# One core, 8x512 tokens through a conditioned attention and gated-MLP block: the MLP's quantised activations transposed by a DMA instead of TensorE and ScalarE

## The chip, the cores and the metric

The kernel runs on one NeuronCore of a Trainium2 chip. The metric is the device time of one execution in microseconds (us); the kernel before takes 729.02 us (median of 3 runs, 727.66 to 732.62).

## What is computed

The input x has 8 sequences of 512 tokens with 256 channels, float32. Each sequence goes through two residual steps; cut to the core:

```python
y = einsum('bnh,boh->bno', x, W[ids]) + b[ids]          # per-sequence linear
q, k, v = silu(y@Wq), silu(y@Wk), y@Wv                  # 16 heads of 16, rotary cos/sin on q and k
out = ((q k^T) * causal_mask) v;  out = (out@Wo) * sigmoid(y@G1@G2)
x = x + layernorm(out)

ctx  = causal_ema(x);  gated = x * sigmoid([x, ctx]@Wg + bg)
mod  = 0.5 + sigmoid(gelu(x@Wn1 + bn1)@Wn2 + bn2)       # 8 time constants
temporal = sum_d blend_d * causal_ema(gated * mod_d, tau_d)
z = layernorm((gelu(x@Wsoma) * sigmoid(temporal@Wtemp + btemp))@Wout)

# MLP: activations rounded to 255 levels per token, weights to {-1, 0, 1}
h = silu(q8(z)@w_gate) * (q8(z)@w_up)                   # 1024 wide
x = x + q8(h)@w_down
```

The change concerns the last line: q8(h), 1024 wide, has to be turned before it can be multiplied by w_down, because the contraction runs over TensorE's partitions.

## The kernel before, in words

The 4096 tokens are 32 chunks (c, 128 tokens, one token per partition), two chunks to a unit (u, 16 of them), four chunks to a sequence. The work is cut into 25 kinds of jobs on TensorE (PE), 24 on ScalarE (ACT), 23 on VectorE (DVE), 9 on GpSimd (POOL) and 10 on SyncE (SP, which issues nearly every DMA). Each job is a small function, and each engine goes through its jobs in an order that is written out in tables: a head, a period that is repeated with k from 2 to 12 (11 times, one unit each), and a tail. An entry ("dn", 2, -7) is job dn for chunk 2k-7; the tables thus set how many units a stage runs behind another. An engine does its jobs strictly in that order: a job whose input is late holds up all that stand behind it. SP's order holds for DMAs too: a DMA that waits for a semaphore keeps the next ones from being issued.

TensorE's results go to seven PSUM banks used in turn (RING = 7). A job's bank is the one that the seventh bank-taker before it used, so a job waits not only for its inputs but until that older job's result has been taken out by ACT or DVE (emptied). Job e takes four banks, gu four, gate and proj two, the others one.

The MLP's stages for a chunk, in order, with their engines:
- zc, zn (DVE): layer norm of wout's result (zc, line 1097, takes it out of PSUM) and rounding; ztr (PE) and zq (ACT) turn it.
- gu (PE): gate and up product, four banks; fh (ACT): silu; fs, fr (DVE): the product HP and its largest value per token.
- hm (POOL), two passes over 128x1024: scale, add a large constant, then subtract it and write bfloat16 into HM. There is one HM.
- htr (PE, line 703): eight 128x128 transposes of HM, four into each of two PSUM banks. hq (ACT, line 896): two copies 128x512 from those banks into HQ, of which there are two (chunk mod 2).
- dn (PE, line 712): eight matmuls of HQ's blocks with w_down; fin (DVE) scales and adds to the residual; st (SP) stores.

The stages around it that matter below: the gated signal is turned (gtr on PE, g on ACT) and goes through DRAM to be laid out over partitions anew: gw (SP, line 397) writes 128 KB to g_rows, gr (SP, line 403) reads it back four times over, 512 KB, into B4; b4 (DVE) multiplies it by blend weights in place; ema (PE) runs the moving averages on it. wout, bn2, zc are the layer norm's product, statistics and first pass; ctx is a scan on DVE; rq and rk apply the rotary tables; e and o are attention's scores and outputs; em (DVE) masks the scores; sm (ACT) is a gelu, for which ScalarE's table is loaded.

Of the kernel before, what the change touches and what calls it, by code (L numbers as in the profile page):

```python
# [29 lines left out]
for _n, _w in (("ident", 128), ("mask", 128), ("diff", 32), ("low", 32), ("sub", 4), ("ncol", 4), ("tail", 1), ("pexp", 512)):  # L30
# [8 lines left out]
    ("cond", 0), ("cond", 1), ("proj", 0), ("proj", 1), ("ktr", 0), ("qtr", 0), ("ktr", 1), ("qtr", 1), ("e", 0), ("low", 0),  # L39
    ("proj", 2), ("o", 0), ("low", 1), ("e", 1), ("gate", 0), ("proj", 3), ("o", 1), ("wo", 0), ("qtr", 2), ("wo", 1), ("ktr", 2),  # L40
    ("wsum", 0), ("wsum", 1), ("xtr", 0), ("xtr", 1), ("cond", 2), ("qtr", 3), ("h1", 0), ("e", 2), ("ktr", 3), ("soma", 0), ("wg", 0),
    ("gate", 1), ("o", 2), ("mod", 0), ("e", 3), ("gtr", 0), ("gtr", 1), ("proj", 4), ("wo", 2), ("o", 3), ("u", 0), ("wo", 3),
    ("low", 2), ("proj", 5), ("wsum", 2), ("xtr", 2), ("xtr", 3), ("qtr", 4), ("ktr", 4), ("soma", 1), ("gate", 2), ("e", 4),
    ("h1", 1), ("ema", 0), ("wg", 1),
# [8 lines left out]
PE_TAIL = (
    ("ktr", 2, -5), ("ztr", 2, -11), ("cond", 1, -2), ("qtr", 2, -5), ("gu", 2, -12), ("mod", 1, -4), ("o", 2, -6), ("ema", 2, -9),
    ("gtr", 2, -8), ("e", 2, -5), ("htr", 2, -13), ("proj", 2, -4), ("wo", 2, -6), ("gu", 2, -11), ("gtr", 2, -7), ("ttr", 1, -5),
    ("dn", 2, -13), ("o", 2, -5), ("low", 1, -2), ("u", 1, -4), ("wo", 2, -5), ("temp", 1, -5), ("htr", 2, -12), ("proj", 2, -3),
    ("xtr", 2, -6), ("wout", 2, -10), ("ktr", 2, -4), ("xtr", 2, -5), ("wout", 2, -9), ("qtr", 2, -4), ("soma", 1, -3), ("ema", 2, -8),
    ("gate", 1, -2), ("e", 2, -4), ("wg", 1, -3), ("dn", 2, -12), ("ztr", 2, -10), ("h1", 1, -3), ("ktr", 2, -3), ("ztr", 2, -9),
    ("cond", 1, -1), ("qtr", 2, -3), ("gu", 2, -10), ("mod", 1, -3), ("o", 2, -4), ("ema", 2, -7), ("gtr", 2, -6), ("e", 2, -3),
    ("htr", 2, -11), ("proj", 2, -2), ("wo", 2, -4), ("gu", 2, -9), ("gtr", 2, -5), ("ttr", 1, -4), ("dn", 2, -11), ("o", 2, -3),  # L60
    ("low", 1, -1), ("u", 1, -3), ("wo", 2, -3), ("temp", 1, -4), ("htr", 2, -10), ("proj", 2, -1), ("xtr", 2, -4), ("wout", 2, -8),
    ("ktr", 2, -2), ("xtr", 2, -3), ("wout", 2, -7), ("qtr", 2, -2), ("soma", 1, -2), ("ema", 2, -6), ("gate", 1, -1), ("e", 2, -2),
# [4 lines left out]
    ("ztr", 2, -6), ("h1", 1, -1), ("ztr", 2, -5), ("gu", 2, -6), ("mod", 1, -1), ("ema", 2, -3), ("gtr", 2, -2), ("htr", 2, -7),
    ("gu", 2, -5), ("gtr", 2, -1), ("ttr", 1, -2), ("dn", 2, -7), ("u", 1, -1), ("temp", 1, -2), ("htr", 2, -6), ("wout", 2, -4),
    ("wout", 2, -3), ("ema", 2, -2), ("dn", 2, -6), ("ztr", 2, -4), ("ztr", 2, -3), ("gu", 2, -4), ("ema", 2, -1), ("htr", 2, -5),
    ("gu", 2, -3), ("ttr", 1, -1), ("dn", 2, -5), ("temp", 1, -1), ("htr", 2, -4), ("wout", 2, -2), ("wout", 2, -1), ("dn", 2, -4),  # L70
# [1246 lines left out]
```

## Time and profile before

| | us |
|---|---|
| median of 3 runs | 729.02 (727.66 to 732.62) |
| the profiled execution's own time | 731.56 |
| its span | 729.2 |
| TensorE busy | 658.9 (90%) |
| VectorE busy | 552.8 (76%) |
| ScalarE busy | 331.3 (45%) |
| GpSimd busy | 300.3 (41%) |

The profile is of one execution. 2.4 us of its time lie around the span. Busy is the time in which an instruction of the engine ran; TensorE's matmuls are pipelined, so its busy time is not the time at its peak. The granted clock of TensorE was 0.963 of full speed on average over the span.

### The profile page before, as it was taken

The page shows a single profiled execution, that of the slowest core. Times are in us where ns is not written, and L with a number is a line of the kernel's source. Part 1 is how long each engine was busy: PE and PEld are TensorE (multiplying, and loading weights), DVE is VectorE, ACT ScalarE, POOL GpSimd, SP SyncE. Part 2 cuts the span into 40 slices and gives each one's busy share as a digit, 9 for nine tenths or more (in the row PEclk, how much of TensorE's full clock was granted, in tenths as well). Part 3 has the DMA queues.
Part 4 walks back from the last instruction along what each step waited for, and adds up shares of the span by engine and source line. Part 5 has one row for each costly group of instructions (what it writes and reads, how often), then busy time and mean ns, then how long its engine had stood idle before and what let it go on. Part 6 is the DMA issues. An engine that isn't in the chain of part 4 may idle for free.

```text
span 729.2 us, 15543 instructions
## 1 busy us (share of the span) xinstructions
PE 658.9 (90%) x5993; PEld 489.8 (67%) x6022; DVE 552.8 (76%) x1068; ACT 331.3 (45%) x694; POOL 300.3 (41%) x313
## 2 busy tenths in 40 slices
...
DMA packets 43244, 45.00 MB, mean 62 GB/s; under 512 B 23459, under 2 KB 36003, under 8 KB 42531
## 3 DMA queue, kind: packets, MB, share of 16 engines
q1 hardware_dynamic: 42884, 43.46, 20.5%
...
q14 instruction: 24, 0.20, 0.1%
...
## 4 chain that ended last, share of the span: by engine, by line
PE 76%; issue 8%; DMA 7%; DVE 4%; POOL 3%; ACT 2%; SPq 1%; POOLq 0%; ACTq 0%; DVEq 0%
PE ps L469 67%; PE ps L472 7%; DMA B<-g_rows 4%; DMA g_rows<-G 2%; PE ps L708 2%; DVE B L915 1%; POOL KP L1170 1%; DVE WGT L921 1%; POOL B L1170 1%; DMA XT<-xT 1%; DVE HP L918 1%; DVE CT L1045 1%; DVE FH L924 0%; ACT L738 0%; POOL X L1170 0%
## 5 line engine op out<-in xcount | busy, mean ns | idle before, releaser
L1170 POOL TENSOR_TENSOR KP<-TH,CS 128x512 f32<-128x512 f32 x32 | 48.8, 1527 | 263.6 <-ACT TH L738 263.6
L915 DVE TENSOR_TENSOR B<-B,BLGS 128x1024 f32<-128x1024 f32 x64 | 89.8, 1444 | 17.3 <-DMA B<-g_rows 17.3
L469 PE MATMUL ps<-WQ,YT 128*128 128x512 f32 (+1 forms) x256 | 91.7, 502 | 0.0
L915 DVE TENSOR_TENSOR EB<-ps,C 128x512 f32<-128x512 f32 x128 | 79.3, 682 | 8.7 <-PE ps L469 8.7
L915 DVE TENSOR_TENSOR HP<-FH,ps 128x512 f32<-128x512 f32 x64 | 42.4, 685 | 54.6 <-ACT FH L738 54.6
L469 PE MATMUL ps<-X1T,W 128*128 128x256 f32 x320 | 80.6, 383 | 1.4 <-DVE CT L1045 1.3
L469 PEld LDWEIGHTS ps<-WQ,YT 128*128 128x128 f32 x256 | 47.4, 194 | 34.6 <-issue 31.7
L469 PEld LDWEIGHTS ps<-X1T,W 128*128 128x128 f32 x320 | 57.5, 191 | 8.1 <-DVE CT L1045 2.2
L469 PE MATMUL ps<-FW,ZQ 128*128 128x512 bf16 x227 | 56.5, 391 | 2.3 <-ACT ZQ L738 0.9
L1217 POOL TENSOR_SCALAR HP<-HP,FT 128x1024 f32<-128x1024 f32 x32 | 41.2, 1287 | 35.1 <-DVE FT L918 35.1
L469 PE MATMUL ps<-QT,KT 32*128 32x128 f32 x1024 | 39.4, 292 | 14.1 <-issue 13.4
L738 ACT ACTIVATE WGT<-ps,HB 128x256 f32<-128x256 f32 x32 | 13.5, 472 | 83.2 <-PE ps L469 83.2
L738 ACT ACT_TABLE_LOAD x38 | 48.8, 1283 | 2.3 <-PEq L1311 1.6
L469 PEld LDWEIGHTS ps<-QT,KT 32*128 32x128 f32 x1024 | 33.5, 194 | 23.6 <-issue 22.6
L738 ACT ACTIVATE FH<-ps,AM 128x512 f32<-128x512 f32 x64 | 42.4, 686 | 13.5 <-PE ps L469 12.6
L738 ACT ACTIVATE TH<-ps 128x512 f32<-128x512 f32 x32 | 19.0, 598 | 61.9 <-PE ps L469 61.9
L469 PEld LDWEIGHTS ps<-FW,ZQ 128*128 128x128 bf16 x256 | 25.4, 101 | 27.5 <-issue 3.3
L469 PE MATMUL ps<-B,ML 128*32 128x256 f32 x512 | 34.8, 390 | 7.6 <-DVE B L915 7.4
L469 PE MATMUL ps<-XT,CW 128*128 128x256 f32 x128 | 34.7, 421 | 7.5 <-DMA XT<-xT 7.5
L1170 POOL TENSOR_TENSOR OG<-OG,B 128x256 f32<-128x256 f32 x32 | 29.6, 926 | 28.6 <-DVE OG L918 28.6
L924 DVE TENSOR_REDUCE FT<-HP 128x1 f32<-128x1024 f32 x32 | 39.0, 1220 | 2.0 <-DVE X L921 0.5
L1220 POOL TENSOR_SCALAR HM<-HP 128x1024 bf16<-128x1024 f32 x32 | 37.7, 1177 | 2.8
...
## 6 DMA issues: line engine op xcount, KB each, us to landing
...
X<-x SPq DMA_DIRECT2D x32, 128.0 KB, 4.9
g_rows<-G SPq DMA_DIRECT2D x32, 128.0 KB
out<-X SPq DMA_DIRECT2D x32, 128.0 KB, 6.0
...
```

Of the source, the lines that this page charges most:

```text
L469: return e0.matmul(o, l, r, start=start, stop=stop, skip_group_check=True)
L472: return e0.transpose(o, i, ident)
L708: m = e0.transpose(half(bank(f"t{n}", c))[:, i * P:(i + 1) * P], HM[:, n * 512 + i * P:n * 512 + (i + 1) * P], IDB[:, :])
L738: return e0.activation(o, i, f, bias=bias, scale=scale)
L915: return e0.tensor_tensor(o, x, y, op)
L918: return e0.tensor_scalar(o, x, s1, None, op0) if op1 is None else e0.tensor_scalar(o, x, s1, s2, op0, op1)
L921: return e0.scalar_tensor_tensor(o, x, s, y, op0, op1)
L924: return e0.tensor_reduce(o, x, AX, op, apply_absolute_value=absolute)
L1045: e0.tensor_tensor_scan(CT[:, h, tok], ALC[:, 0:1].to_broadcast([P, CH]), X1T[:, k, h, tok], CT[:, h, CH - 1:CH] if i else 0.0, ALU.mult, ...
L1170: return e0.tensor_tensor(o, x, y, op)
L1217: e0.tensor_scalar(HP[:, s, :], HP[:, s, :], FT[:, s, 2:3], MAGIC, ALU.mult, ALU.add).then_inc(g["hx"], 1)
L1220: e0.tensor_scalar(HM[:, :], HP[:, s, :], -MAGIC, 1.0, ALU.add, ALU.mult).then_inc(g["hm"], 1)
```

## The change

The transposes of HM and the copies behind them go away. A new SP job, hq, transposes HM into HQ with one DMA from SBUF to SBUF per chunk, 32 in all. dn waits for that DMA's semaphore; hm's second pass waits for it too, since it writes the only HM (before, it waited for htr). HQ keeps its size and its two buffers.

```diff
-        HQ = sb("HQ", [P, 2, 1024], bf16)
+        HQ = sb("HQ", [P, 2, 8, P], bf16)
...
+            def hq(c):
+                s = c % 2
+                e.wait_ge(g["hm"], c + 1)
+                e.wait_ge(t["dn"], c - 1)
+                e0.dma_start_transpose(HQ[:, s, :, :], HM[:, :]).then_inc(d[f"hq{s}"], 16)
...
-            def htr(c):
-                e.wait_ge(g["hm"], c + 1)
-                for n in range(2):
-                    e.wait_ge(*emptied(f"t{n}", c))
-                    for i in range(4):
-                        m = e0.transpose(half(bank(f"t{n}", c))[:, i * P:(i + 1) * P], HM[:, n * 512 + i * P:n * 512 + (i + 1) * P], IDB[:, :])
-
-                    m.then_inc(t["htr"], 1)
...
             def dn(c):
-                e.wait_ge(a["hq"], 2 * c + 2)
+                e.wait_ge(d[f"hq{c % 2}"], 16 * (c // 2 + 1))
...
-                    m = mm(bank("dn", c)[:, 0:256], HQ[:, c % 2, i * P:(i + 1) * P], wdn[:, i, :], i == 0, i == 7)
+                    m = mm(bank("dn", c)[:, 0:256], HQ[:, c % 2, i, :], wdn[:, i, :], i == 0, i == 7)
...
-            def hq(c):
-                for n in range(2):
-                    e.wait_ge(t["htr"], 2 * c + n + 1)
-                    e.wait_ge(t["dn"], c - 1)
-
-                    af(HQ[:, c % 2, n * 512:(n + 1) * 512], half(bank(f"t{n}", c))[:, 0:512], ACT.Copy).then_inc(a["hq"], 1)
...
                 e.wait_ge(g["hx"], c + 1)
-                e.wait_ge(t["htr"], 2 * c)
+                e.wait_ge(d["hq0"], 16 * ((c + 1) // 2))
+                e.wait_ge(d["hq1"], 16 * (c // 2))
                 e0.tensor_scalar(HM[:, :], HP[:, s, :], -MAGIC, 1.0, ALU.add, ALU.mult).then_inc(g["hm"], 1)
```

With htr the two bank-takers t0 and t1 leave the ring. All fifteen order tables are new; a few entries of SP's period:

```diff
-    ("gw", 2, -2), ("xin", 2, 2), ("mw", 1, -1), ("load", 1, 2), ("ffw", 1, 2), ("ubl", 1, -1), ("gr", 2, -2), ("st", 2, -10),
-    ("mr", 1, -1), ("uw", 1, 0), ("xin", 2, 3), ("gw", 2, -1), ("st", 2, -9), ("gr", 2, -1),
+    ("gr", 2, -3), ("ffw", 1, 1), ("xin", 2, 1), ("st", 2, -10), ("uw", 1, -1), ("xin", 2, 2), ("hq", 2, -7), ("st", 2, -9),
+    ("mw", 1, -1), ("ubl", 1, -1), ("load", 1, 2), ("gw", 2, -2), ("gr", 2, -2), ("mr", 1, -1), ("gw", 2, -1), ("hq", 2, -6),
```

What that does to the instructions is shown at three places.

TensorE, in the second half of a period: wo (W,OT), temp (TT,W), then htr (IDB,HM) and the projection of the next chunk (WQ,YT). Before:

```order
L469 MATMUL ps<-W,OT 128x256 x2
L469 MATMUL ps<-TT,W 128x256 x4
L708 MATMUL ps<-IDB,HM 128x128 x8
L469 MATMUL ps<-WQ,YT 128x512 x2
L469 MATMUL ps<-WQ,YT 128x256 x2
L472 MATMUL ps<-C,X 128x128 x2
```

and in the changed kernel:

```order
L475 MATMUL ps<-W,OT 128x256 x2
L475 MATMUL ps<-TT,W 128x256 x4
L475 MATMUL ps<-WQ,YT 128x512 x2
L475 MATMUL ps<-WQ,YT 128x256 x2
L478 MATMUL ps<-C,X 128x128 x2
L478 MATMUL ps<-C,KP 128x128 x4
```

The eight transposes are gone; the jobs around them follow each other directly.

VectorE, at the end of a period: b4, bn2 (BN_STATS, BN_AGGR), zc of the even chunk (first ZN row), the scan ctx (CT), rq (QP) and zc of the odd chunk (ZN with ps1). Before:

```order
L915 TENSOR_TENSOR B4<-B4,BLGS 128x1024 x2
L1092 BN_STATS BN2<-ps5 128x6
L1092 BN_STATS BN2<-ps1 128x6
L1095 BN_AGGR MV2<-BN2 128x2 x2
L921 SCALAR_TENSOR_TENSOR ZN<-ps5,MV2,B 128x256
L1045 SCALAR_TENSOR_TENSOR CT<-ALC,X1T 128x256 x2
L915 TENSOR_TENSOR QP<-TH,CS 128x512
L921 SCALAR_TENSOR_TENSOR ZN<-ps1,MV2,B 128x256
```

and in the changed kernel:

```order
L905 TENSOR_TENSOR B4<-B4,BLGS 128x1024 x2
L1082 BN_STATS BN2<-ps6 128x6
L1082 BN_STATS BN2<-ps1 128x6
L1085 BN_AGGR MV2<-BN2 128x2 x2
L911 SCALAR_TENSOR_TENSOR ZN<-ps6,MV2,B 128x256
L1035 SCALAR_TENSOR_TENSOR CT<-ALC,X1T 128x256 x2
L911 SCALAR_TENSOR_TENSOR ZN<-ps1,MV2,B 128x256
```

rq has moved from between the scan and the odd chunk's zc to behind zn.

SP, one period, from the write of the even chunk's gated rows (gw) on: gw, gr, the loads of X (xin), the stores (st), the four small reads into MODT (mr). Before:

```order
L401 DMA g_rows<-G 4x32x256
L383 DMA X<-x 128x256
L415 DMA mod_rows<-MOD 128x2x8
L409 DMA B<-g_rows 128x1x1024
L387 DMA out<-X 128x256
L423 DMA MODT<-mod_rows 32x8x2 x4
L383 DMA X<-x 128x256
L401 DMA g_rows<-G 4x32x256
L387 DMA out<-X 128x256
L409 DMA B<-g_rows 128x1x1024
```

and in the changed kernel:

```order
L399 DMA g_rows<-G 4x32x256
L407 DMA B<-g_rows 128x1x1024
L421 DMA MODT<-mod_rows 32x8x2 x4
L399 DMA g_rows<-G 4x32x256
L428 DMA_TRANSPOSE HQ<-HM 128x8x128
L407 DMA B<-g_rows 128x1x1024
L381 DMA X<-x 128x256
L385 DMA out<-X 128x256
L381 DMA X<-x 128x256
L428 DMA_TRANSPOSE HQ<-HM 128x8x128
L385 DMA out<-X 128x256
```

Two transposes join each period: one stands between the odd chunk's gw and gr, the other between a load and a store. The loads and stores that stood among gw and gr have moved behind them.

## Rows read from the trace of the kernel before

**Rows 1.** Stages: us, busy us of each engine (instructions), TensorE's clock, DMA share, GB/s.

```profile
0.00:104.00 104.00, 74.67 (x618) 54.69 (x622) 80.43 (x117) 41.85 (x80) 39.30 (x37) 0.87 0.33 114
104.00:642.00 538.00, 523.16 (x4978) 395.43 (x4998) 415.57 (x827) 259.47 (x554) 231.19 (x246) 1.00 0.20 54
642.00:729.00 87.00, 61.08 (x405) 39.71 (x405) 56.81 (x127) 29.93 (x60) 29.83 (x31) 0.85 0.16 46
```

**Rows 2.** The chain that ended last, share of the span by engine.

```profile
PE 76%; issue 8%; DMA 7%; DVE 4%; POOL 3%; ACT 2%; SPq 1%; POOLq 0%; ACTq 0%; DVEq 0%
```

**Rows 3.** Pieces of that chain, 104 to 645 us: start us, us, what.

```profile
135.72 1.31 issue
174.42 1.06 issue
...
620.88 1.00 issue
```

**Rows 4.** TensorE's timeline in one period: start us, us, instructions.

```profile
384.04 1.04 PE L469 MATMUL ps<-FW,HQ 128*128 128x256 bf16 x8
...
395.39 0.62 PE L708 MATMUL ps<-IDB,HM 128*128 128x128 bf16 x8
395.85 2.80 PE L469 MATMUL ps<-WQ,YT 128*128 128x512 f32 x8
```

**Rows 5.** Line 708 alone, by stages: TensorE's matmul and weight-load time (instructions).

```profile
163.70:642.00 478.30, 14.70 (x192) 12.32 (x192) 1.00 0.20 54
```

**Rows 6.** Groups of instructions: busy us, mean ns, idle before them.

```profile
L738 ACT ACT_TABLE_LOAD x38 | 48.8, 1283 | 2.3 <-PEq L1311 1.6
...
L738 ACT ACTIVATE HQ<-ps 128x512 bf16<-128x512 bf16 x64 | 34.8, 603 | 7.1 <-PE ps L708 7.1
```

**Rows 7.** Timeline around one gap of TensorE: three rows of VectorE, one of TensorE.

```profile
409.73 3.42 DVE L915 TENSOR_TENSOR B<-B,BLGS 128x1024 f32<-128x1024 f32 x2
...
416.84 1.53 DVE L915 TENSOR_TENSOR QP<-TH,CS 128x512 f32<-128x512 f32 x1
418.30 0.47 DVE L921 SCALAR_TENSOR_TENSOR ZN<-ps,MV,B 128x256 f32<-128x256 f32 x1
...
418.87 1.17 PE L469 MATMUL ps<-QT,KT 32*128 32x128 f32 x32 [1.00 <-issue]
```

**Rows 8.** GpSimd's timeline: hm's second pass for an even chunk.

```profile
402.89 1.04 POOL L1220 TENSOR_SCALAR HM<-HP 128x1024 bf16<-128x1024 f32 x1
```

**Rows 9.** DMA: packets, MB, share of 16 engines; issue to landing; a chain piece.

```profile
q1 hardware_dynamic: 42884, 43.46, 20.5%
...
UBL<-blend_rows SPq DMA_DIRECT2D x1, 128.0 KB, 2.5
...
639.94 9.95 DMA B<-g_rows
```

**Rows 10.** Timeline: SP's gr of both chunks, b4 of the odd chunk, ema.

```profile
398.55 0.54 SPq L409 DMA_DIRECT2D B<-g_rows  x1
...
410.50 0.53 SPq L409 DMA_DIRECT2D B<-g_rows  x1
...
385.75 2.35 DVE L915 TENSOR_TENSOR B<-B,BLGS 128x1024 f32<-128x1024 f32 x2
...
392.46 1.05 PE L469 MATMUL ps<-B,ML 128*32 128x256 f32 x16
```

**Rows 11.** Timeline of the last two chunks: hm's second passes and the last dn.

```profile
717.92 1.04 POOL L1220 TENSOR_SCALAR HM<-HP 128x1024 bf16<-128x1024 f32 x1
...
721.53 1.04 POOL L1220 TENSOR_SCALAR HM<-HP 128x1024 bf16<-128x1024 f32 x1
...
724.41 1.89 PE L469 MATMUL ps<-FW,HQ 128*128 128x256 bf16 x8 [0.75 <-ACT HQ L738]
```

**Rows 12.** A piece of the chain in the tail: the last gw.

```profile
673.49 8.08 DMA g_rows<-G
```

**Rows 13.** VectorE's timeline in the head: rq of chunk 2, with the wait before it.

```profile
35.12 0.69 DVE L915 TENSOR_TENSOR QP<-TH,CS 128x512 f32<-128x512 f32 x1 [3.19 <-ACT TH L738]
```

More of the change, by code:

```diff
@@ L38 @@
 PE_HEAD = (
[L39 to L42, printed above, removed]
@@ L43 @@
[L43 to L44 removed]
+    ("cond", 0), ("proj", 0), ("proj", 1), ("ktr", 0), ("qtr", 0), ("low", 0), ("ktr", 1), ("e", 0), ("qtr", 1), ("cond", 1), ("o", 0),
+    ("gate", 0), ("e", 1), ("wo", 0), ("o", 1), ("proj", 2), ("wo", 1), ("wsum", 0), ("proj", 3), ("low", 1), ("xtr", 0), ("qtr", 2),
+    ("qtr", 3), ("ktr", 2), ("xtr", 1), ("ktr", 3), ("wsum", 1), ("h1", 0), ("soma", 0), ("e", 2), ("cond", 2), ("wg", 0), ("mod", 0),
@@ L45 @@
+    ("o", 2), ("gate", 1), ("proj", 4), ("e", 3), ("low", 2), ("gtr", 0), ("wo", 2), ("o", 3), ("gtr", 1), ("wo", 3), ("u", 0),
+    ("proj", 5), ("ktr", 4), ("xtr", 2), ("xtr", 3), ("qtr", 4), ("wsum", 2), ("soma", 1), ("ema", 0), ("gate", 2), ("e", 4),
+    ("h1", 1), ("wg", 1),
 )
 PE_PERIOD = (
-    ("ktr", 2, 1), ("ztr", 2, -5), ("cond", 1, 1), ("qtr", 2, 1), ("gu", 2, -6), ("mod", 1, -1), ("o", 2, 0), ("ema", 2, -3),
-    ("gtr", 2, -2), ("e", 2, 1), ("htr", 2, -7), ("proj", 2, 2), ("wo", 2, 0), ("gu", 2, -5), ("gtr", 2, -1), ("ttr", 1, -2),
@@ L49 @@
-    ("dn", 2, -7), ("o", 2, 1), ("low", 1, 1), ("u", 1, -1), ("wo", 2, 1), ("temp", 1, -2), ("htr", 2, -6), ("proj", 2, 3),
-    ("wsum", 1, 1), ("xtr", 2, 0), ("wout", 2, -4), ("ktr", 2, 2), ("xtr", 2, 1), ("wout", 2, -3), ("qtr", 2, 2), ("soma", 1, 0),
-    ("ema", 2, -2), ("gate", 1, 1), ("e", 2, 2), ("wg", 1, 0), ("dn", 2, -6), ("ztr", 2, -4), ("h1", 1, 0),
+    ("ktr", 2, 1), ("qtr", 2, 1), ("cond", 1, 1), ("dn", 2, -8), ("mod", 1, -1), ("ztr", 2, -5), ("gu", 2, -6), ("o", 2, 0),
+    ("ema", 2, -3), ("e", 2, 1), ("gtr", 2, -2), ("wo", 2, 0), ("proj", 2, 2), ("gu", 2, -5), ("gtr", 2, -1), ("ttr", 1, -2),
@@ L52 @@
+    ("dn", 2, -7), ("o", 2, 1), ("u", 1, -1), ("low", 1, 1), ("wo", 2, 1), ("temp", 1, -2), ("proj", 2, 3), ("wsum", 1, 1),
+    ("xtr", 2, 0), ("ktr", 2, 2), ("wout", 2, -4), ("xtr", 2, 1), ("wout", 2, -3), ("qtr", 2, 2), ("soma", 1, 0), ("gate", 1, 1),
+    ("ema", 2, -2), ("e", 2, 2), ("wg", 1, 0), ("h1", 1, 0), ("ztr", 2, -4),
 )
 PE_TAIL = (
-    ("ktr", 2, -5), ("ztr", 2, -11), ("cond", 1, -2), ("qtr", 2, -5), ("gu", 2, -12), ("mod", 1, -4), ("o", 2, -6), ("ema", 2, -9),
-    ("gtr", 2, -8), ("e", 2, -5), ("htr", 2, -13), ("proj", 2, -4), ("wo", 2, -6), ("gu", 2, -11), ("gtr", 2, -7), ("ttr", 1, -5),
@@ L56 @@
[L56 to L59, printed above, removed]
@@ L67 @@
[L67 to L70, printed above, removed]
@@ L71 @@
-    ("ztr", 2, -2), ("ztr", 2, -1), ("gu", 2, -2), ("htr", 2, -3), ("gu", 2, -1), ("dn", 2, -3), ("htr", 2, -2), ("dn", 2, -2),
-    ("htr", 2, -1), ("dn", 2, -1),
+    ("ktr", 2, -5), ("qtr", 2, -5), ("cond", 1, -2), ("dn", 2, -14), ("mod", 1, -4), ("ztr", 2, -11), ("gu", 2, -12), ("o", 2, -6),
+    ("ema", 2, -9), ("e", 2, -5), ("gtr", 2, -8), ("wo", 2, -6), ("proj", 2, -4), ("gu", 2, -11), ("gtr", 2, -7), ("ttr", 1, -5),
+    ("dn", 2, -13), ("o", 2, -5), ("u", 1, -4), ("low", 1, -2), ("wo", 2, -5), ("temp", 1, -5), ("proj", 2, -3), ("xtr", 2, -6),
@@ new lines @@
+    ("ktr", 2, -4), ("wout", 2, -10), ("xtr", 2, -5), ("wout", 2, -9), ("qtr", 2, -4), ("soma", 1, -3), ("gate", 1, -2),
+    ("ema", 2, -8), ("e", 2, -4), ("wg", 1, -3), ("h1", 1, -3), ("ztr", 2, -10), ("ktr", 2, -3), ("qtr", 2, -3), ("cond", 1, -1),
+    ("dn", 2, -12), ("mod", 1, -3), ("ztr", 2, -9), ("gu", 2, -10), ("o", 2, -4), ("ema", 2, -7), ("e", 2, -3), ("gtr", 2, -6),
+    ("wo", 2, -4), ("proj", 2, -2), ("gu", 2, -9), ("gtr", 2, -5), ("ttr", 1, -4), ("dn", 2, -11), ("o", 2, -3), ("u", 1, -3),
@@ new lines @@
+    ("low", 1, -1), ("wo", 2, -3), ("temp", 1, -4), ("proj", 2, -1), ("xtr", 2, -4), ("ktr", 2, -2), ("wout", 2, -8), ("xtr", 2, -3),
+    ("wout", 2, -7), ("qtr", 2, -2), ("soma", 1, -2), ("gate", 1, -1), ("ema", 2, -6), ("e", 2, -2), ("wg", 1, -2), ("h1", 1, -2),
+    ("ztr", 2, -8), ("ktr", 2, -1), ("qtr", 2, -1), ("dn", 2, -10), ("mod", 1, -2), ("ztr", 2, -7), ("gu", 2, -8), ("o", 2, -2),
+    ("ema", 2, -5), ("e", 2, -1), ("gtr", 2, -4), ("wo", 2, -2), ("gu", 2, -7), ("gtr", 2, -3), ("ttr", 1, -3), ("dn", 2, -9),
@@ new lines @@
+    ("o", 2, -1), ("u", 1, -2), ("wo", 2, -1), ("temp", 1, -3), ("xtr", 2, -2), ("wout", 2, -6), ("xtr", 2, -1), ("wout", 2, -5),
+    ("soma", 1, -1), ("ema", 2, -4), ("wg", 1, -1), ("h1", 1, -1), ("ztr", 2, -6), ("dn", 2, -8), ("mod", 1, -1), ("ztr", 2, -5),
+    ("gu", 2, -6), ("ema", 2, -3), ("gtr", 2, -2), ("gu", 2, -5), ("gtr", 2, -1), ("ttr", 1, -2), ("dn", 2, -7), ("u", 1, -1),
+    ("temp", 1, -2), ("wout", 2, -4), ("wout", 2, -3), ("ema", 2, -2), ("ztr", 2, -4), ("dn", 2, -6), ("ztr", 2, -3), ("gu", 2, -4),
@@ L73 @@
+    ("ema", 2, -1), ("gu", 2, -3), ("ttr", 1, -1), ("dn", 2, -5), ("temp", 1, -1), ("wout", 2, -2), ("wout", 2, -1), ("ztr", 2, -2),
+    ("dn", 2, -4), ("ztr", 2, -1), ("gu", 2, -2), ("gu", 2, -1), ("dn", 2, -3), ("dn", 2, -2), ("dn", 2, -1),
 )
 ACT_HEAD = (
[4 rows of a table removed]
[4 rows of a table added]
 )
 ACT_PERIOD = (
[5 rows of a table removed]
[4 rows of a table added]
 )
 ACT_TAIL = (
[16 rows of a table removed]
[14 rows of a table added]
 )
 DVE_HEAD = (
-    ("rot", 0), ("rot", 1), ("rq", 0), ("rq", 1), ("em", 0), ("rq", 2), ("tab0", 0), ("em", 1), ("wred", 0), ("rq", 3), ("og", 0),
-    ("og", 1), ("on", 0), ("wred", 1), ("on", 1), ("quant", 0), ("tab1", 0), ("quant", 1), ("ctx", 0), ("em", 2), ("tab2", 0),
+    ("rot", 0), ("rot", 1), ("rq", 0), ("rq", 1), ("em", 0), ("tab0", 0), ("em", 1), ("og", 0), ("wred", 0), ("tab1", 0), ("on", 0),
@@ L170 @@
          "wg": ("wg",), "soma": ("soma",), "gtr": ("gtr",), "u": ("u",), "ema": ("ema",), "ttr": ("ttr",), "temp": ("temp",), "wout": ("wout",),
-         "ztr": ("ztr",), "gu": ("g0", "p0", "g1", "p1"), "htr": ("t0", "t1"), "dn": ("dn",)}
+         "ztr": ("ztr",), "gu": ("g0", "p0", "g1", "p1"), "dn": ("dn",)}
 RING = 7
```

30 lines of the change are left out of this document (14 added, 16 removed), and 120 rows, old and new, of tables (ACT_HEAD, ACT_PERIOD, ACT_TAIL, DVE_PERIOD).

## Prediction

> **What bounds the kernel now.** I read the stages first, then the chain that ended last, then TensorE's timeline in one period. The stages show three parts [rows 1]. From 104 to 642 us TensorE is busy 523 of 538 us at full clock, while VectorE has 77% and the others under half: this part goes at TensorE's pace. Before and after it TensorE is busy 72% and 70% at a lower clock; there chains of single steps decide. The chain agrees: 76% of it lies on TensorE [rows 2]. So one us less on TensorE is worth a us between 104 and 642 as long as nothing else becomes late, and little outside.
>
> In that middle part the chain has just one repeated hole, "issue", once a period: 13 times, the first 1.31 us, the next 1.06, the last 1.00, together 13.4 us [rows 3]. From the second to the last are 446.5 us and 11 periods: 40.6 us each.
>
> **The change, part by part.**
>
> *Transposes off TensorE.* One htr starts at 395.39 and the next job at 395.85: 0.46 us for eight transposes, 0.057 us each [rows 4]. In the middle part there are 192 of them, so 24 htr [rows 5], in a stretch without other holes: 24 x 0.46 = 11.0 us gained, and 0.5 for the one more that stands in the tail's chain. The other seven htr lie in the tail, beside waits.
>
> *Copies off ScalarE.* 64 copies of 603 ns, 34.8 us [rows 6], on an engine that is 48% busy in the middle part [rows 1]: nothing by itself.
>
> *The hole of each period.* The page calls it "issue"; I read a bank. Job e takes four banks; its second is the seventh back, that of the odd chunk's wout, and zc empties it. zc's ZN row runs from 418.30 to 418.77, and e starts at 418.87 after its 1.00 us of idle [rows 7]. Ahead of zc stands rq (QP), from 416.84. The change puts rq behind, so zc can start 418.30 - 416.84 = 1.46 us earlier. But with htr gone from between temp and wout, TensorE reaches e 0.46 us earlier, while b4 (3.42 us, to 413.15) still holds bn2 and zc back. 1.00 + 0.46 - 1.46 leaves nothing over: the hole just closes, and anything late opens it again. Bounds 0 and 13.4 us; I take two thirds, 9 us.
>
> *The DMA in place of both.* No DMA transpose is in the trace. Call L the time from its issue to its landing. Nearest rows: 128 KB in 2.5 us, and the longest common transfer, gr with 512 KB, 9.95 us [rows 9]. By packets: 42884 took 20.5% of 16 engines' 729.2 us, 55.8 ns each [rows 9]; HM is 256 KB in 256-byte pieces, 1024 pieces over 16 engines, 3.6 us. I take L = 5 us, between 2.5 and 9.95, nearer the first since it moves half of gr's bytes and touches no DRAM. In the middle part L itself is hidden: hm ends an even chunk at 403.93 [rows 8], and its dn comes one period after 384.04 [rows 4], at 424.6, over 20 us later; the tables put the odd chunk's hm and dn as far apart.
>
> The Trainium skill ("VectorE: DVE Perf Modes", section "The three transpose paths") speaks against the exchange: it gives 390 ns for a 128x128 bf16 transpose on TensorE and 1309 ns by the DMA crossbar. The trace has 57 ns where eight follow each other, and no run so far has the DMA. By that page eight would take about 10.5 us, an estimate. "Advanced Engine Details and Errata", section "X-Bar Transpose (TRN2)", of the same skill speaks for it: there such DMAs go at about 90% of a plain copy's rate.
>
> *What queues behind it.* On SP the transpose of an even chunk stands between the odd chunk's gw and gr, so gr is behind it in the queue; gr feeds b4, and behind b4 on VectorE stand fin, modv, gt (which gtr waits for) and fs. Now the odd gr goes out at 410.50 and takes 9.95, landing at about 420.5; its b4 starts one period after 385.75, at 426.3; b4 ends 4.4 us before its ema [rows 9, 10]. That is 5.8 + 4.4, some 10 us of cover, less the 2 us by which the period gets shorter: 8 us. At L = 5 it costs nothing; beyond 8 each us costs a us per period.
>
> *The tail.* Here L counts twice, since there is one HM. Before, chunk 30's HM is done at 718.96, chunk 31's second pass starts at 721.53, the last dn at 724.41 [rows 11]. Now that pass waits for chunk 30's transpose to land, takes 1.04, and dn waits for another: 718.96 + L + 1.04 + L = 720.0 + 2L. Against 724.41 that is 2L - 4.4: +5.6 us at L = 5, +0.6 at 2.5, +15.5 at 9.95. Further, the last gw already takes 8.08 us in the queue [rows 12], and a transpose now goes between it and the last gr, on the chain: between 0 and L, I take +1.5.
>
> *The head.* tab0's long reduction, which GpSimd's blend waits for, now follows em of chunk 0 and no longer rq of chunk 2, which waits 3.19 us [rows 13]. Against it the new order of ScalarE has 40 table loads instead of 38, 1.28 us each [rows 6], both in the head. Some 20 us of idle TensorE there can move by several us either way; I take -2, bounds -6 and +3.
>
> *Sum.* -11.0 - 0.5 - 9 + 5.6 + 1.5 - 2 = -15.4 us. The profiled execution took 731.56 us (729.2 of span and 2.4 around it): 716.2. The median of the runs is 729.02, which gives 713.6; I say 714.
>
> **The rivals.**
> - *Larger gain.* L at its lower bound, the hole closed in full, the head at its best: -11.0 - 0.5 - 13.4 + 0.6 - 6 = -30.3, 699 us. For it: each of these is a bound set by rows. Against: all at once.
> - *No change.* The hole stays, since b4 or the even gr comes a us later in a shorter period, and L is 7: -11.0 - 0.5 + 0 + 9.6 + 2 = 0, 729 us. For it: the hole closes with no margin at all, and TensorE's order is now followed by engines with less cover. Against: VectorE idles 23% of the middle part, so it can catch up.
> - *Slower: the transpose holds SP's queue.* Place: between the odd chunk's gw and gr. If it takes 9.95 us, as gr does, the 8 us of cover are exceeded by 2 us in each of 12 periods: +24. With the tail's 15.5 and 5 more before the last gr: -11.0 - 0.5 - 9 + 24 + 15.5 + 5 - 2 = +22, 751 us. It decides from about L = 9. This is what the page with 1309 ns per block would do. Against: its bytes are half of gr's, and its packets come to 3.6 us.
>
> **How the numbers follow.** Forecast 0.56 (its own range 703 to 722), larger gain 0.14, no change 0.18, slower 0.12. A difference under 1% (7.3 us) is about what a measurement of this kernel cannot tell from none. Faster by over 1% means below 721.7: nearly all of the forecast and the larger gain, 0.67. Within 1%: the no-change case and the forecast's upper edge, 0.20. Slower: the queue case and what of the second goes over 736, 0.13. The range of 698 to 734 leaves out the queue case and the outer parts of the larger gain and of no change, under 0.2.
>
> **What would show it.** Line 708's rows gone and the period at 38.7 to 39.5 us instead of 40.6: the first two terms. No "issue" of 1 us ahead of e, ZN right behind CT on VectorE: the hole. The transposes' issue-to-landing median: L itself. TensorE's waits in the middle part naming b4's tile B or the DMA into HQ: the queue case. In the last 25 us, hm's second pass waiting for the DMA into HQ, and dn at 720 + 2L. I am wrong if L is above 9 us, if the transpose keeps SP from issuing for long, or if the period stays near 40 us because another bank or buffer ends last in place of zc.

## Result and profile after

The changed kernel takes 709.03 us (median of 4 runs, 707.23 to 711.01), the kernel before 729.9 us beside it (median of 4, 727.66 to 732.62): a ratio of 0.9706, 95% interval 0.9666 to 0.9746. It is faster by 2.9%. The prediction said 714 us, with a range of 698 to 734.

The stages of the profiled execution of after (707.44 us, span 705.5), with the columns of [rows 1]:

```profile
0.00:104.00 104.00, 75.91 (x635) 54.82 (x636) 83.14 (x122) 45.03 (x83) 36.62 (x37) 0.87 0.34 115
104.00:620.00 516.00, 514.63 (x4846) 385.23 (x4844) 410.44 (x831) 236.10 (x508) 249.10 (x252) 1.00 0.37 69
620.00:705.00 85.00, 51.52 (x287) 32.07 (x286) 56.13 (x116) 21.31 (x42) 23.53 (x25) 0.83 0.35 67
```

In the middle part TensorE is now busy 514.6 of 516 us: of the 15 us that it stood idle there before 1.4 are left. The DMA engines' share went from 0.20 to 0.37. The chain by engine, to hold against [rows 2]:

```profile
PE 76%; DVE 10%; DMA 9%; issue 3%; POOL 1%; ACT 0%; POOLq 0%; SPq 0%; ACTq 0%; DVEq 0%
```

"issue" fell from 8% to 3%; the pieces of [rows 3] have no counterpart in the middle part. Around an even e, three rows of VectorE's timeline and one of TensorE's:

```profile
360.44 1.98 DVE L1035 TENSOR_TENSOR_SCAN CT<-ALC,X1T 128x256 f32<-128x256 f32 x2
362.34 0.45 DVE L911 SCALAR_TENSOR_TENSOR ZN<-ps,MV,B 128x256 f32<-128x256 f32 x1
365.60 0.68 DVE L905 TENSOR_TENSOR QP<-TH,CS 128x512 f32<-128x512 f32 x1
```
```profile
363.70 1.17 PE L475 MATMUL ps<-QT,KT 32*128 32x128 f32 x32
```

Against [rows 7]: zc's ZN stands right behind the scan and ends at 362.79, 0.9 us before e, which starts without idle time.

The transposes themselves: SP's instruction (ns min, median, max), and from issue to landing.

```profile
L428 SPq DMA_TRANSPOSE HQ<-HM x32: 1237/1274/4504, 159.6 to 697.7; - x32
DMA to landing us min/median/max: 3.0/4.2/8.0
```

**Where the time went.** The same job in both kernels marks the parts: e of chunk 8, the first whose hole repeats, and e of chunk 30, the last. Before, they start where the pieces of [rows 3] end (174.42 + 1.06, 620.88 + 1.00); after, these are TensorE's rows:

```profile
170.59 1.17 PE L475 MATMUL ps<-QT,KT 32*128 32x128 f32 x32
595.27 1.17 PE L475 MATMUL ps<-QT,KT 32*128 32x128 f32 x32
```

| part | before | after | difference |
|---|---|---|---|
| start to e(8) | 175.5 | 170.6 | -4.9 |
| e(8) to e(30), 11 periods | 446.4 (40.58 each) | 424.7 (38.61 each) | -21.7 |
| e(30) to the end of the span | 107.3 | 110.2 | +2.9 |

Nearly all of the gain lies in the shorter period: 21.7 of the 23.7 us by which the two spans differ. The experiments ask what it is made of.

### The profile page after: what moved, and what is told of

Its sections match the earlier page's. It is cut to its first block, busy times and chain, and to the rows that moved or that the text cites. A ratio compares the mean times of both kernels' runs of the same rounds, so it can differ in the third digit from the quotient of the medians.

```text
span 705.5 us, 15004 instructions
## 1 busy us (share of the span) xinstructions
PE 642.1 (91%) x5766; PEld 472.1 (67%) x5766; DVE 549.7 (78%) x1068; ACT 302.4 (43%) x632; POOL 309.2 (44%) x313
## 3 DMA queue, kind: packets, MB, share of 16 engines
q1 hardware_dynamic: 76676, 51.85, 35.3%
## 4 chain that ended last, share of the span: by engine, by line
PE 76%; DVE 10%; DMA 9%; issue 3%; POOL 1%; ACT 0%; POOLq 0%; SPq 0%; ACTq 0%; DVEq 0%
PE ps L475 69%; PE ps L478 7%; DMA B<-g_rows 5%; DMA g_rows<-G 2%; DVE B L905 2%; DVE EB L911 1%; DVE HP L908 1%; DMA HQ<-HM 1%; DVE EB L905 1%; DVE EB L908 1%; DVE FH L914 1%; DMA TT<-bpack 0%; DVE X L908 0%; DVE ZN L911 0%; DVE BN L1082 0%
## 5 line engine op out<-in xcount | busy, mean ns | idle before, releaser
L905 DVE TENSOR_TENSOR B<-B,BLGS 128x1024 f32<-128x1024 f32 x64 | 99.4, 1592 | 19.0 <-DMA B<-g_rows 18.8
L475 PE MATMUL ps<-WQ,YT 128*128 128x512 f32 (+1 forms) x256 | 88.1, 488 | 0.9 <-ACT YT L735 0.9
L475 PE MATMUL ps<-FW,ZQ 128*128 128x512 bf16 x256 | 61.9, 386 | 0.0
L1160 POOL TENSOR_TENSOR X<-X,B 128x256 f32<-128x256 f32 x32 | 25.4, 797 | 67.6 <-DMA X<-x 67.6
L1160 POOL TENSOR_TENSOR KP<-TH,CS 128x512 f32<-128x512 f32 x32 | 45.7, 1429 | 14.8 <-ACT TH L735 14.8
L475 PE MATMUL ps<-FW,HQ 128*128 128x256 bf16 x256 | 36.2, 288 | 8.6 <-DMA HQ<-HM 8.6
L735 ACT ACTIVATE WGT<-ps,HB 128x256 f32<-128x256 f32 x32 | 13.4, 472 | 71.3 <-PE ps L475 71.3
L1211 POOL TENSOR_SCALAR HM<-HP 128x1024 bf16<-128x1024 f32 x32 | 41.5, 1297 | 3.5 <-DMA HQ<-HM 0.8
L1181 POOL TENSOR_SCALAR RS<-MV,EPS 128x1 f32<-128x1 f32 x32 | 14.6, 457 | 57.7 <-DVE MV L1019 57.7
L911 DVE SCALAR_TENSOR_TENSOR X<-ps,FT,X 128x256 f32<-128x256 f32 x32 | 15.4, 480 | 31.4 <-PE ps L475 31.3
```

Source lines behind the costliest of these rows:

```text
L475: return e0.matmul(o, l, r, start=start, stop=stop, skip_group_check=True)
L735: return e0.activation(o, i, f, bias=bias, scale=scale)
L905: return e0.tensor_tensor(o, x, y, op)
L911: return e0.scalar_tensor_tensor(o, x, s, y, op0, op1)
L1160: return e0.tensor_tensor(o, x, y, op)
L1181: e0.tensor_scalar(RS[:, s, 0:1], MV[:, s, 1:2], EPS[:, 0:1], None, ALU.add).then_inc(g["rs0"], 1)
```

## Experiments

The kernels were run in four groups, each beside the kernel before; the row of before is that of the first group (its medians in the others are 729.28 to 731.01 us), and each ratio is to the kernel before of the same group. "Period" is (e(30) - e(8)) / 11 and "hole" TensorE's idle time ahead of an even e, both read from TensorE's rows of the one trace that each kernel has.

| kernel | median us | ratio to before (95%) | period | hole | e(30) to end |
|---|---|---|---|---|---|
| before | 729.9 | | 40.58 | 1.00 | 107.3 |
| changed | 709.03 | 0.9706 (0.9666 to 0.9746) | 38.61 | none | 110.2 |
| changed, once more (a_again) | 709.01 | 0.9716 (0.9694 to 0.9738) | 38.60 | none | 111.3 |
| b_rqfwd | 719.62 | 0.9868 (0.9846 to 0.9891) | 39.54 | none | 110.0 |
| b_dma | 725.60 | 0.9941 (0.9922 to 0.9961) | 40.15 | 1.05 | 111.6 |
| b_dma_rqfwd | 713.30 | 0.9774 (0.9746 to 0.9802) | 39.09 | none | 110.6 |
| b_dma_rqfwd_on | 709.58 | 0.9721 (0.9680 to 0.9762) | 38.68 | none | 108.8 |
| a_tensor | 721.73 | 0.9872 (0.9837 to 0.9907) | 39.77 | none | 111.6 |
| a_rqback | 710.21 | 0.9737 (0.9717 to 0.9756) | 38.64 | 0 to 0.5 | 112.1 |
| a_rqback_hm | 733.48 | 1.0041 (1.0007 to 1.0075) | 40.70 | 1.37 | 112.8 |
| a_hold1 | 710.88 | 0.9734 (0.9710 to 0.9758) | 38.66 | none | 113.3 |
| a_hold2 | 780.82 (one run) | | 43.21 | none | 131.9 |
| a_mixed | 706.72 | 0.9686 (0.9659 to 0.9713) | 38.61 | none | 108.3 |

### rq alone, on the kernel before (b_rqfwd)

```diff
 DVE_PERIOD (and the same three times in DVE_TAIL)
-    ("ctx", 1, -1), ("rq", 2, 1), ("tab2", 1, -1), ("zc", 2, -5), ("zn", 1, -3), ("em", 2, 0),
+    ("ctx", 1, -1), ("tab2", 1, -1), ("zc", 2, -5), ("zn", 1, -3), ("rq", 2, 1), ("em", 2, 0),
```

> The kernel before, with one edit: rq of the next odd chunk moved behind the odd zc and zn on VectorE, nothing else. Theory bank: zc comes 1.46 us earlier, the hole of 1.00 us ahead of each even e closes, the period goes from 40.6 to 39.6 us, 13 holes give 11 to 13 us: 716 to 718 us. Rival, other orders: what e waits for is paced by something else (b4, the transfer into B), the hole stays at 1 us: 727 to 731 us.

The hole is gone and the period 1.04 us shorter; the odd zc (366.84 to 367.29) now ends 0.53 us ahead of e:

```profile
366.84 0.45 DVE L921 SCALAR_TENSOR_TENSOR ZN<-ps,MV,B 128x256 f32<-128x256 f32 x1
```
```profile
367.82 1.17 PE L469 MATMUL ps<-QT,KT 32*128 32x128 f32 x32
```

That fits the bank that the odd zc empties as what the page called "issue", with rq in front of zc; a_rqback_hm below is the test the other way round. The time missed the forecast by 2 us: eleven periods give 11.4 us and the two early holes 2.4, but the medians of this group differ by 9.7. The stretch after e(30) is 2.7 us longer in this trace, with TensorE still doing the transposes; what lengthens it was not taken apart.

### The DMA alone, and both (b_dma, b_dma_rqfwd)

```diff
 PE_PERIOD, ACT_PERIOD and tails
-    ("e", 2, 1), ("htr", 2, -7), ("proj", 2, 2),  ...  ("temp", 1, -2), ("htr", 2, -6), ("proj", 2, 3),
+    ("e", 2, 1), ("proj", 2, 2),  ...  ("temp", 1, -2), ("proj", 2, 3),
 SP_PERIOD
-    ("gw", 2, -2), ... ("gw", 2, -1), ("st", 2, -9), ("gr", 2, -1),
+    ("hq", 2, -7), ("gw", 2, -2), ... ("gw", 2, -1), ("hq", 2, -6), ("st", 2, -9), ("gr", 2, -1),
```

> The kernel before with its own orders, but with the MLP activations turned by the transposing DMA: htr is taken out of TensorE's order and hq out of ScalarE's, and hq is put into SP's (the odd chunk's at the start of a period, the even chunk's behind the odd gw). rq stays in front of the odd zc. Theory bank: TensorE saves 2 x 0.46 us a period, but the hole stays, since zc is as late as before. If VectorE's chain to zc follows TensorE, the period falls by the whole 0.92 us to 39.65; if not, the hole grows by the 0.46 us that stood between temp and e, and it falls by 0.46 to 40.1 us. With the tail longer by 2 to 3 us: 720 to 726 us, with a hole of 1.0 to 1.5 us a period. Rival, queue: the transposes hold SP up and delay B: 729 us or more, with TensorE waiting for B. Rival, transposes alone: the hole closes without moving rq: below 716 us.

> Both edits on the kernel before: the transposing DMA and rq moved behind the odd zn, all other orders as before. Theory bank: the two gains add up, the period is that of the changed kernel, 38.6 to 38.8 us, and the time is 729 - 11 - 11 + 2 = 709 us, within 5 us of the changed kernel (head and tail differ). Rival, other orders: the rest of the new orders is needed for the short period; then the hole stays in part, 714 to 722 us.

The DMA without moving rq shortens the period by 0.43 us and keeps the hole (1.05 us), so it is not the hole that took the other half of the 0.92 us of two htr. With rq moved too, the DMA takes 0.45 us off b_rqfwd's 39.54: again half. The expectation of 709 us failed; the time came out near the rival's 714 to 722, but not for its reason, since no hole is left. TensorE's and GpSimd's timelines of b_dma_rqfwd show who has the rest; C,X is the odd chunk's xtr, X<-OG,X its x1:

```profile
360.78 0.44 PE L479 MATMUL ps<-C,X 128*128 128x128 f32 x2 [0.21 <-POOL X L1161]
```
```profile
354.97 0.72 POOL L1161 TENSOR_TENSOR OG<-OG,B 128x256 f32<-128x256 f32 x1 [1.69 <-DVE OG L909]
355.77 0.73 POOL L1161 TENSOR_TENSOR X<-OG,X 128x256 f32<-128x256 f32 x1
356.48 0.30 POOL L1182 TENSOR_SCALAR RS<-MV,EPS 128x1 f32<-128x1 f32 x1
```

and the waits of 160 to 590 us (us in total, times, longest):

```profile
PEld ps L479 <- POOL X L1161: 5.2, 11, 0.7
PE ps L479 <- POOL X L1161: 2.6, 11, 0.4
```

Once a period TensorE waits for X1. In b_dma the same wait stands at the same place (0.23 us at 405.49); there the hole follows it, and how the two share the other half was not taken apart. The second htr stood between temp and the projection, ahead of xtr; it had been the cover for this chain, wo on TensorE, og and on on VectorE, RS and x1 on GpSimd. GpSimd starts the odd chunk's RS only at 356.48, when it is done with the even chunk's OG and X, for which it had waited 1.69 us: VectorE releases them by on, which in this order stands behind fin, fr and rq.

### on ahead of fin (b_dma_rqfwd_on)

```diff
 DVE_PERIOD (and the same four times in DVE_TAIL), on top of b_dma_rqfwd
-    ("og", 2, -2), ("fs", 2, -7), ("fin", 2, -9), ("fr", 2, -7), ("rq", 2, 0), ("rot", 1, 3), ("on", 2, -2),
+    ("og", 2, -2), ("fs", 2, -7), ("on", 2, -2), ("fin", 2, -9), ("fr", 2, -7), ("rq", 2, 0), ("rot", 1, 3),
```

> The kernel before with the transposing DMA and rq moved (period 39.09 us), and one more edit: on VectorE on of the even chunk goes ahead of fin, fr and rq. Theory X1: without the htr between temp and proj TensorE comes to the odd chunk's xtr 0.46 us earlier and waits there for GpSimd's X1, which is late because GpSimd does the even chunk's OG and X, released late by on, just when the odd chunk's RS is ready. With on some 3 us earlier that collision goes and with it the wait of 0.7 us a period: period 38.6 us, about 5 us less than without the edit: 708 us. Rival, other orders: X1 is late for another reason, or another wait takes its place: 712 to 715 us.

As the theory had it: the period is 38.68 us. GpSimd's rows at the same place, against those above:

```profile
352.62 0.73 POOL L1161 TENSOR_TENSOR OG<-OG,B 128x256 f32<-128x256 f32 x1
355.34 0.29 POOL L1182 TENSOR_SCALAR RS<-MV,EPS 128x1 f32<-128x1 f32 x1 [0.71 <-DVE MV L1020]
```

RS now waits for its own input and not for GpSimd. The gain is read from the period, 0.40 us shorter in each of eleven; the intervals of the two ratios (up to 0.9762 and from 0.9746) still overlap. So three edits on the kernel before, the DMA, rq behind zn and on ahead of fin, give what the changed kernel gives with all its tables set anew (0.9721 against 0.9706 and 0.9716). In the changed kernel on of the even chunk stands ahead of fin as well; that it is worth as much there was not tried.

### TensorE's transposes in the new orders (a_tensor)

```diff
 the changed kernel's tables
-    ("gtr", 2, -2), ("wo", 2, 0),  ...  ("temp", 1, -2), ("proj", 2, 3),
+    ("gtr", 2, -2), ("htr", 2, -7), ("wo", 2, 0),  ...  ("temp", 1, -2), ("htr", 2, -6), ("proj", 2, 3),
```

> The changed kernel's orders, with the old way of turning: htr is put back into TensorE's order (the odd chunk's behind gtr of the even chunk, the even chunk's behind temp), its copies hq into ScalarE's, and the transposing DMA goes. Theory exchange: in the new orders TensorE has no hole and waits 0.2 us a period at most, so both htr of 0.46 us lengthen the period, 38.6 to 39.5 us, 11 us in all; the tail gets 2 to 3 us shorter: 717 us (714 to 720). Rival, orders alone: what the changed kernel gained came from the orders and the exchange was free either way: 705 to 710 us.

The period grows by 1.16 us, somewhat more than 2 x 0.46: from the start of an htr to the next job TensorE takes 1.05 us a period here, the rest is spread. In the new orders the exchange brings 12.8 us in eleven periods; the rival that the orders alone did it is out. The time lies above the forecast, since the period grew by more and the stretch from e(30) did not get shorter (111.6 us). Without the DMA the new orders still bring 8.3 us against the kernel before (730.03 in this group), about what rq alone brings. Counted this way, 40% of the changed kernel's 20.9 us come from the orders.

### rq put back, and hm beside it (a_rqback, a_rqback_hm)

```diff
 a_rqback, in DVE_PERIOD and DVE_TAIL
-    ("zc", 2, -5), ("zn", 1, -3), ("tab1", 1, 1), ("rq", 2, 1),
+    ("rq", 2, 1), ("zc", 2, -5), ("zn", 1, -3), ("tab1", 1, 1),
 a_rqback_hm, in POOL_PERIOD and POOL_TAIL as well
-    ("rk", 2, 3), ("rs2", 1, -2), ("xb", 2, 3), ("hm", 2, -5), ("hm", 2, -4),
+    ("rk", 2, 3), ("hm", 2, -5), ("rs2", 1, -2), ("xb", 2, 3), ("hm", 2, -4),
```

> The changed kernel, with one edit: rq of the next odd chunk goes back to its old place on VectorE, between ctx and the odd chunk's zc. Theory bank (e's second bank is emptied by the odd zc, and rq in front of it made it late): in the changed kernel zc's ZN row ends at 362.79 and e starts at 363.70, 0.9 us later; rq takes 1.53 us, so zc would end about 0.6 us after the time at which TensorE wants e. A hole of 0.6 to 1.5 us comes back ahead of each even e, the period goes from 38.6 to 39.2 or 40.0 us, and the time rises by 7 to 16 us, to 714 to 723 us. Rival, other orders: the hole was closed by the rest of the new orders or by the missing transposes, rq's place does not matter: 707 to 711 us, no hole.

> The changed kernel with rq in its old place on VectorE (which alone left the period at 38.64 us) and, on GpSimd, hm of the odd chunk put ahead of rs2, where it stood before, so that its two passes run while VectorE is at rq and zc. Theory shared: the same rq took 1.53 us in the kernel before, where GpSimd ran KP and HM beside it, and 0.66 us with rq put back in the changed kernel, where GpSimd stood idle; VectorE's and GpSimd's elementwise operations slow each other. Then rq takes 1.2 to 1.5 us again, zc ends 0.5 to 0.9 us later, past the time at which TensorE wants e, and the hole comes back with 0.2 to 0.7 us a period; zn also waits for rs2, some 2 us later. Period 38.9 to 39.6 us, 713 to 721 us. Rival, no influence of GpSimd: rq stays at 0.66 us, no hole ahead of e, 709 to 712 us.

In a_rqback my theory lost and the rival won: with rq back in its old place the period stays at 38.64 us. VectorE's rows of a_rqback say why:

```profile
362.33 0.66 DVE L905 TENSOR_TENSOR QP<-TH,CS 128x512 f32<-128x512 f32 x1
362.91 0.47 DVE L911 SCALAR_TENSOR_TENSOR ZN<-ps,MV,B 128x256 f32<-128x256 f32 x1
```

The same rq that took 1.53 us in [rows 7] takes 0.66 here, and zc ends at 363.38, before e's start at 363.71. In the kernel before GpSimd was at hm's two passes then:

```profile
416.35 1.49 POOL L1217 TENSOR_SCALAR HP<-HP,FT 128x1024 f32<-128x1024 f32 x1
417.92 1.35 POOL L1220 TENSOR_SCALAR HM<-HP 128x1024 bf16<-128x1024 f32 x1
```

In a_rqback it has only the two columns of RS, until 362.92. a_rqback_hm puts one hm back beside rq; VectorE, GpSimd, TensorE:

```profile
371.74 1.46 DVE L905 TENSOR_TENSOR QP<-TH,CS 128x512 f32<-128x512 f32 x1
373.12 0.47 DVE L911 SCALAR_TENSOR_TENSOR ZN<-ps,MV,B 128x256 f32<-128x256 f32 x1
```
```profile
371.37 1.29 POOL L1211 TENSOR_SCALAR HM<-HP 128x1024 bf16<-128x1024 f32 x1
```
```profile
373.69 1.17 PE L475 MATMUL ps<-QT,KT 32*128 32x128 f32 x32 [1.37 <-issue]
```

rq takes 1.46 us, zc ends at 373.59, and e starts 0.10 us later, the same distance as in the kernel before (418.77 and 418.87 in [rows 7]): the hole is back with 1.37 us. So the hole had two ways to close, and the change has both: rq behind zc (enough by itself in b_rqfwd), or no hm beside rq (enough by itself in a_rqback). With neither, the period is 40.70 us and the kernel is as slow as the one before, well over the forecast of 713 to 721 us. Not all of these 2.06 us are the hole: eight of the eleven periods take 40.04 us on average, 1.40 more than in a_rqback, at full granted clock; the other three take 41.9 to 43.5 us, and TensorE's granted clock was 0.96, 0.96 and 0.92 in them. One of either kind, with the columns of [rows 1]:

```profile
455.44:495.32 39.88, 38.41 (x359) 28.57 (x361) 32.13 (x62) 17.69 (x38) 18.69 (x20) 1.00 0.40 62
575.73:619.20 43.47, 42.00 (x358) 31.81 (x361) 31.86 (x63) 17.69 (x38) 18.18 (x20) 0.92 0.41 54
```

So the hole costs its 1.4 us a period and the clock the other 0.7 on average; why the clock fell in these three no run shows.

### SP held until the transpose has landed (a_hold1, a_hold2)

```diff
 hq on SP
                 e0.dma_start_transpose(HQ[:, s, :, :], HM[:, :]).then_inc(d[f"hq{s}"], 16)
+                e.wait_ge(d[f"hq{s}"], 16 * (c // 2) + 16)
```

(a_hold2: the transpose, the wait, the transpose and the wait again, with all counts doubled.)

> The changed kernel, but SP waits for the landing of each transpose before it issues the next transfer; one transpose for each chunk, as before. Theory cover: the even chunk's transpose goes out at 352.0, lands 4 to 6 us later, and the odd gr behind it went out at 357.0 anyway, when gw had landed: 0 to 1.5 us later, within its 2.4 us of slack at b4; the odd chunk's transpose at 371.4 is over before the even gw at 381.3. Period 38.6 to 38.9 us, 0 to 3 us in all: 707 to 712 us. Rival, queue: each us for which SP is held costs a us, as the run with two transposes might be read: 3 us more of holding for each transpose, two a period, 6 us x 11: 750 us or more.

> The changed kernel with each transpose made twice into the same place, SP waiting for the landing of each before it goes on, so that SP's queue is held for two landings (some 8 us at the median of 4.2). In the changed kernel the odd gr goes out at 357.0, when its gw has landed, and the transpose ahead of it at 352.0. Theory cover: gr goes out 3 to 4 us later, b4, which has 2.4 us of slack there and 4.4 us to its ema, about 1 us later: period 38.6 to 38.9 us; the tail has two landings more in its chain, 2 x 3.05 = 6 us: 714 to 720 us. Rival, queue: there is no cover, each us for which SP is held lengthens the period: 4 us x 12 and the tail, 755 us or more.

Waiting for one landing costs the period nothing (38.66 us): the cover is there. (The stretch from e(30) is 2 to 3 us longer than in the two runs of the changed kernel, which was not taken apart.) Two landings cost 4.6 us a period and 21 us behind e(30), in a single run: here the rival came nearer, and my 3 to 4 us for gr within its slack was not the whole of it. Of the 4.6 us TensorE stands idle for 3.4 (busy 437.6 of the 475.3 us from e(8) to e(30)); the other 1.2 are work that takes longer (437.6 against 424.7 us), at a granted clock of 0.96 against 1.00. SP's rows in one period of a_hold2:

```profile
404.33 1.26 SPq L428 DMA_TRANSPOSE HQ<-HM  x1
409.29 1.23 SPq L430 DMA_TRANSPOSE HQ<-HM  x1
413.27 0.56 SPq L399 DMA_DIRECT2D g_rows<-G  x1
416.65 0.53 SPq L407 DMA_DIRECT2D B<-g_rows  x1
...
422.29 3.63 SPq L428 DMA_TRANSPOSE HQ<-HM  x1
428.64 1.23 SPq L430 DMA_TRANSPOSE HQ<-HM  x1
431.69 0.55 SPq L407 DMA_DIRECT2D B<-g_rows  x1
```

The odd gr goes out at 431.69, 9.4 us after the transpose ahead of it, where the changed kernel has 5.0 (352.00 and 357.00). But the even chunk is hit too: its gated rows were copied out of PSUM at 408.48 to 408.86, and its gw goes out at 413.27, because the odd chunk's two transposes hold SP until 412.3. VectorE then waits for B in both chunks:

```profile
426.06 3.21 DVE L908 TENSOR_TENSOR B<-B,BLGS 128x1024 f32<-128x1024 f32 x2 [4.29 <-DMA B<-g_rows]
441.39 2.90 DVE L908 TENSOR_TENSOR B<-B,BLGS 128x1024 f32<-128x1024 f32 x2 [3.20 <-DMA B<-g_rows]
```

For the even chunk there is hardly any slack to begin with: in the changed kernel its gr goes out at 346.28 and b4 starts at 355.69, 9.4 us later, and the last two gr on its chain take 9.03 and 8.80. The prediction counted the odd chunk's cover alone.

### The last two chunks by TensorE (a_mixed)

```diff
 tails: htr and hq of chunks 30 and 31 on TensorE and ScalarE, none on SP
-    ("dn", 2, -3), ("dn", 2, -2), ("dn", 2, -1),
+    ("dn", 2, -3), ("htr", 2, -2), ("dn", 2, -2), ("htr", 2, -1), ("dn", 2, -1),
```

> The changed kernel, but the last two chunks are turned by TensorE and copied by ScalarE, both idle there, in place of the transposing DMA. Theory tail: in the changed kernel HM of chunk 30 is done at 693.40, its transpose lands at 696.47, hm's second pass for chunk 31 starts at 696.62 instead of 695.95 and its transpose takes 3.04 us more until dn. With TensorE hm's second pass is not held up (0.7 us less), and from HM to dn it takes 1.84 us, as in the kernel before, in place of 3.09 (1.25 us less): 2.0 us less than the changed kernel, the stretch from e of chunk 30 to the end 108.2 in place of 110.2 us. Rival: TensorE's clock or ScalarE's table loads eat it up: no difference.

> The changed kernel itself, as the measure for the two beside it. Every theory: 707 to 711 us.

The chain of the changed kernel's end, beside [rows 11]:

```profile
692.35 1.05 POOL HM L1211
693.40 0.02 issue
693.42 3.05 DMA HQ<-HM
...
696.59 1.09 POOLq L204
697.68 0.02 issue
697.70 3.04 DMA HQ<-HM
700.74 0.05 issue
700.79 1.90 PE ps L475 x8
```

From chunk 30's HM to the last dn it takes 7.39 us (693.40 to 700.79), against 5.45 before (718.96 to 724.41): 1.94 more. In a_mixed HM ends at 694.36 and the last dn starts at 699.81, 5.45 again:

```profile
693.31 1.05 POOL L1235 TENSOR_SCALAR HM<-HP 128x1024 bf16<-128x1024 f32 x1
```
```profile
699.81 1.89 PE L477 MATMUL ps<-FW,HQ 128*128 128x256 bf16 x8 [0.75 <-ACT HQ L749]
```

The stretch from e(30) is 108.3 us, 1.9 and 3.0 less than in the two runs of the changed kernel. a_mixed is the fastest kernel here, 706.72 us, but the intervals overlap: the rows show 2 us, the times do not separate them.

## The prediction, step by step

**TensorE's pace, one us for one us.** Right for the changed kernel as a whole, wrong as stated. I took the middle part for "a stretch without other holes" that has only one thing to close. Two htr were also cover, the second for X1's chain; with the DMA alone only half of their 0.92 us arrives. That the sum of -11 us came out (a period shorter by 39.54 - 38.61 = 0.93 us beyond the hole, 10.2 us in eleven) is in part luck: in the b_ kernels the other half comes from an edit whose worth I had not priced, on ahead of fin.

**The hole.** Right in its mechanism, mis-sized: I took 9 us of 13.4, and all came, 11.4 in the eleven periods and the two of 1.31 and 1.06 ahead of them. The step that failed is "the hole just closes, and anything late opens it again". In the new order zc ends 0.91 us ahead of e. Half of that is there with hm still beside VectorE (b_dma_rqfwd_on: zc's end at 364.91, e at 365.36): the 0.46 us by which TensorE comes earlier did not use up the margin, since VectorE's chain came earlier with it and was not held at b4. The other half is the pair of scans in front of zc, 1.98 us in place of 2.44, with hm no longer beside it. That rq's own length depends on GpSimd (QP's mean went from 1028 to 698 ns) the prediction did not have at all.

**L, from the transpose's issue to its landing.** 4.2 us at the median, not 5; 3.04 where nothing else is in the queue. The packets' estimate of 3.6 us was nearer than what I took. Hidden in the middle part, as said.

**The queue.** a_hold1 bears out the cover, a_hold2 the rival's mechanism: SP held for 9.4 us does make the kernel slower, by 4.6 us a period where I had 2, because the even chunk's gw is held up too and TensorE's granted clock falls. What the rival had wrong was only how long a transpose takes: at 4.2 us, and with SP free again after 1.3 to 4.5, the queue is not held long enough.

**The tail.** 2L - 4.4 is right with L = 3.05: 1.7, against 1.94 read. The 1.5 us for the last gw was wrong in sign: [rows 12]'s 8.08 us are 3.29 in the changed kernel. From the two chains, the last gr before, then gw and gr after:

```profile
681.63 9.14 DMA B<-g_rows
```
```profile
639.91 3.29 DMA g_rows<-G
643.27 8.80 DMA B<-g_rows
```

The last gr lands 56.8 us behind e(30) in place of 68.9. That e(30) to the end is nevertheless 2.9 us longer lies behind it: from this landing to the last TP on ScalarE (673.16, before 700.38) the chain takes 21.1 us in place of 9.6, with bn2, zc and zn and TensorE's jobs behind them now on it. This part is no transpose's, and the prediction had no term for it; b_rqfwd too has 2.7 us more behind e(30), without any transposing DMA.

**The head.** e(8) starts 4.9 us earlier; 2.4 of it are the two early holes. The other 2.5 are not the new head's: the b_ kernels, with the head of before, have e(8) at 170.0 to 171.9 us, the same as the changed kernel. In the one trace of the kernel before 2.0 us of them go between e(0) and e(1): 10.33 us at a granted clock of 0.68, against 8.31 at 0.87 in b_rqfwd with the same head. The 2 us that I took for tab0 have no support.

**Sum.** By these readings -11.4 - 2.4 - 10.2 + 2.9 = -21.1 us, and with the 2.5 us of the head -23.6, where the two spans differ by 23.7. The medians differ by 20.9 only: the execution profiled of the kernel before lies 1.7 us above its median, that of the changed kernel 1.6 below. Against the forecast's -15.4 the hole gave 4.8 us more and the tail took 3.7 us less (2.9 for 5.6 + 1.5 - 0.5), and both errors go the same way.
